# Norm weights as broadcast operands into the residual buffer, and one self-attention's loads without the wait for a clear

**Profiler page.** The page is one execution under the profiler, slowest core; times in us unless marked ns, Lnnn a source line. Parts: engine busy times, 40 slices in busy tenths (PEclk is TensorE's granted clock), DMA queues, the critical chain, the costliest instruction groups (busy, mean ns, idle before and its releaser), DMA issues. The chain is left out here.

```text
span 5699.7 us, 115909 instructions
## 1 busy us (share of the span) xinstructions
PE 4800.4 (84%) x39915; PEld 3002.5 (53%) x39915; DVE 3798.2 (67%) x8078; ACT 2764.8 (49%) x3520; POOL 1918.3 (34%) x1366
## 2 busy tenths in 40 slices
PE   5995999999999977339997299999999999999762
PEld 4663555555555545226665155555565565556431
DVE  5775787877777754756673566666666666666347
ACT  3441555555555542215554145555555555555435
POOL 1220000000000003324452246665666666665410
PEclk9996999999999987559998589999999999999886
DMA  1211313121121200447670134443443443444100
GB/s 59 62 46 41 74 38 73 38 66 46 51 61 37 71 5 0 93 96 171 159 175 4 26 98 104 103 104 99 102 102 100 103 103 103 103 104 100 28 4 15
DMA packets 318124, 423.18 MB, mean 74 GB/s; under 512 B 95109, under 2 KB 196362, under 8 KB 315530
## 3 DMA queue, kind: packets, MB, share of 16 engines
q1 hardware_dynamic: 316298, 409.38, 29.4%
q10 hardware_dynamic: 1280, 6.56, 0.5%
HBM read 160.55 MB, written 97.80 MB: 45 GB/s over the span
## 5 line engine op out<-in xcount | busy, mean ns | idle before, releaser
L1807 DVE TENSOR_REDUCE c_maxima<-c_psA 128x1 f32<-128x512 f32 (+1 forms) x3328 | 2075.7, 664 | 717.7 <-PE c_psA L1581 669.1
L1446 ACT ACTIVATE YT<-c_psS 128x1024 f32<-128x1024 f32 (+1 forms) x1664 | 1634.2, 1022 | 1293.7 <-PE c_psS L1607 640.0
L1581 PE MATMUL c_psA<-c_KS,c_QS 96*128 96x512 f32 (+1 forms) x4096 | 1251.6, 393 | 116.9 <-DVE c_KP L1784 51.8
L1362 POOL TENSOR_TENSOR c_sums<-c_sums,YT 128x1024 f32<-128x1024 f32 x448 | 1064.1, 2375 | 93.7 <-POOL c_sums L1362 77.4
L1581 PEld LDWEIGHTS c_psA<-c_KS,c_QS 96*128 96x128 f32 x4096 | 662.4, 191 | 542.7 <-issue 259.8
L1624 PE MATMUL c_psO<-YT,XO 128*32 128x256 f32 (+1 forms) x9984 | 770.3, 389 | 2.2 <-ACT YT L1446 1.8
L1611 PE MATMUL c_psS<-c_QS,c_KS 98*128 98x256 f32 (+1 forms) x3328 | 506.0, 290 | 8.1 <-issue 6.4
L1607 PE MATMUL c_psS<-c_QS,c_KS 98*128 98x512 f32 (+1 forms) x1664 | 495.4, 410 | 7.3 <-issue 7.0
L1611 PEld LDWEIGHTS c_psS<-c_QS,c_KS 98*128 98x128 f32 (+1 forms) x3328 | 443.7, 186 | 85.2 <-issue 41.4
L1624 PEld LDWEIGHTS c_psO<-YT,XO 128*32 128x32 f32 (+1 forms) x9984 | 234.4, 108 | 352.2 <-issue 240.8
L879 DVE TENSOR_REDUCE a_neg_max<-a_psA 128x2 f32<-128x512 f32 (+1 forms) x448 | 283.6, 685 | 114.2 <-PE a_psA L677 113.2
(11 more groups left out here) (285 smaller groups left out, 5910.2 us busy)
## 6 DMA issues: line engine op xcount, KB each, us to landing
c_KS<-c_KP SPq DMA_DIRECT2D x1536, 64.0 KB, 2.0
c_KS<-c_KP SPq DMA_DIRECT2D x768, 72.1 KB, 2.1
c_KS<-c_k_parts SPq DMA_DIRECT2D x48, 800.5 KB, 11.0
c_k_parts<-c_KP SPq DMA_DIRECT2D x16, 1601.0 KB
a_KS<-a_k_parts SPq DMA_DIRECT2D x48, 512.0 KB
a_QS<-a_q_parts SPq DMA_DIRECT2D x48, 512.0 KB
c_QS<-c_q_parts SPq DMA_DIRECT2D x192, 128.0 KB
c_q_parts<-c_QP SPq DMA_DIRECT2D x80, 256.0 KB
```

The costliest lines, as they stand in the source:

```text
L1362: nc.gpsimd.tensor_tensor(sums[:, :, :], before, E[:, (k * KT + q) % ER, :, :], ALU.add).then_inc(added, 1)
L1446: nc.scalar.activation(E[0:n, (k * KT + kt) % ER, :, :], psS[0:n, (k * KT + kt) % SR, :, :], ACT.Exp, scale=scale).then_inc(exped, 1)
L1581: ins = mm(psA[:, slot, j * n:j * n + n], QS[0:MAX_AT, slot_q, g if small else 0, hh, qt * P:qt * P + P], KS[0:MAX_AT, slot_k, g if small ...
L1807: nc.vector.tensor_reduce(maxima[:, qt, heads[0]:heads[0] + len(heads), c], src, AX.X, ALU.max).then_inc(free[job[0]], 1)
```

**Starting point.**

- median of 3 runs: 5709.03 us (5705.13 to 5713.48)
- profiled execution, its own time: 5701.58 us
- its span in the trace: 5699.7 us
- mean granted TensorE clock: 0.923 of full speed
- TensorE matmul busy: 4800.4 us (84%)
- VectorE busy: 3798.2 us (67%)
- ScalarE busy: 2764.8 us (49%)
- GpSimd busy: 1918.3 us (34%)

**Computes.**

```python
def _ln(x, g, b):
    m = jnp.mean(x, -1, keepdims=True)
    v = jnp.var(x, -1, keepdims=True)
    return (x - m) * jax.lax.rsqrt(v + 1e-05) * g + b

# layer 0: x = x + self- and cross-attention of layernorm(x), heads of 8; x = x + ternary feed-forward
# layer 1, on xx = layernorm(x), heads of 32:
x = _ln(xx, ln1_g, ln1_b)
x = x + _mha(x, x, ...)     # norms x twice (lnx, lny), self-attention, feed-forward inside
x = _ln(x, ln2_g, ln2_b)
x = x + _mha(x, ee, ...)    # cross-attention over the context, feed-forward inside
# then a quantized feed-forward
```

**Change tried.** The multiplication by the weight and the addition of the bias each become one instruction over four tiles, with the weight's row repeated by a broadcast operand. The addition writes straight into the residual buffer; the copy to it is gone, and the next norm reads its input there. In the second self-attention, SyncE, ScalarE and TensorE no longer wait for `cleared` ahead of loads, first evictions and projections; TensorE still waits for it before it scores. Where `small` is true nothing is changed.

```diff
-                sp.wait_ge(cleared, n_first)
                 if small:
+                    sp.wait_ge(cleared, n_first)
                     for dst, src in ((wq[:, :], w["wq"]), ...
...
-                sp.wait_ge(cleared, n_stacks)
+                if small:
+                    sp.wait_ge(cleared, n_stacks)
                 for u in range(2):
                     ring.take(UQ)
                     write_parts(q_parts, QP, q_written, u)
...
-                act.wait_ge(cleared, n_first)
+                if small:
+                    act.wait_ge(cleared, n_first)
                 for u in range(2):
...
-                act.wait_ge(cleared, n_values)
+                if small:
+                    act.wait_ge(cleared, n_values)
                 values_of(0)
...
                 pe.wait_ge(loaded, 16 * n_load)
-                pe.wait_ge(cleared, n_first)
+                if small:
+                    pe.wait_ge(cleared, n_first)
...
                             order.link_apart(norm[half].apply(dve, i * LN + k, zs[half], x[half]), r)
                             if g is not None:
-                                for t in range(HN):
-                                    ins = nc.vector.tensor_mul(zs[half][:, t, :], zs[half][:, t, :], gain[:, n_gain, 0, :])
-                                order.link(ins)
-                                for t in range(HN):
-                                    ins = nc.vector.tensor_add(zs[half][:, t, :], zs[half][:, t, :], gain[:, n_gain, 1, :])
-                                order.link_apart(ins, r)
-                            if keep is not None:
-                                nc.vector.tensor_copy(keep[:, bass.ds(i * TN + half * HN, HN), :], zs[half])
-                        x = zs
+                                over = [gain[:, n_gain, a, :].unsqueeze(1).to_broadcast([P, HN, C]) for a in range(2)]
+                                kept_in = keep[:, bass.ds(i * TN + half * HN, HN), :]
+                                order.link(nc.vector.tensor_mul(zs[half], zs[half], over[0]))
+                                order.link_apart(nc.vector.tensor_add(kept_in, zs[half], over[1]), r)
+                        x = zs if g is None else [keep[:, bass.ds(i * TN + half * HN, HN), :] for half in range(2)]
```

**Effect.** New time over old: 0.9962, so close to no change.

| | before | after |
|---|---|---|
| median of six runs | 5707.34 us (5704.83 to 5713.48) | 5685.12 us (5681.57 to 5690.88) |
| ratio | | 0.9962, 95% interval 0.9949 to 0.9975 |
| span of the profiled execution | 5699.7 us | 5682.6 us |
| mean granted TensorE clock | 0.923 | 0.924 |
| VectorE busy, instructions | 3798.2 us, 8078 | 3788.2 us, 7966 |

The kernel is faster by 22.2 us by the medians; the ratio's interval is 14 to 29 us. The 112 instructions that VectorE lost are 16 half-turns times seven: eight small multiplications and additions and a copy became two operations.

A forecast was written before the change was run, and what follows sets the result against it. The prediction took two serial stretches to set the pace: the norms, bound by VectorE, and the second self-attention's opening, waiting for weights. Savings of 12.8 and 8.0 us sum to 20.8 off 5709.0, giving 5688 us, range 5677 to 5699.

The forecast's parts named there:

- The norms as VectorE's own chain: Norms with weight and bias: a half-turn falls from 2.40 to 1.60 us, 16 halves, 12.8 us less, all on the path.
- A broadcast operand at the price of a full one: Norms' merged operations: a 128x512 operation with a broadcast operand costs 0.685 us, like an addition from SBUF.
- The rival in which it halves VectorE's rate: Norms: two operations of 1.37 us, 2.97 us a half, 9.1 us more; loads gain nothing; 5718 us; chance of slower 0.02.
- Merging and dropping the copy: Norms: eight operations of 128 columns become two of 512 and the copy goes, together 0.80 us less a half-turn.
- The loads: Second self-attention's opening: weight transfers start 8.4 us earlier at best, about when GpSimd enters the block; counted as 8.0 us.
- The rest follows in series.: Everything behind the changed stretches follows in series, so both savings come off whole: 20.8 us off 5709.0.

**Why the prediction was right in its sum, and where its terms were off.**

The main cause of the gain is that two chains on the critical path became shorter: VectorE's in two norms stages, by 5.8 us each, and the opening of the second self-attention, where the weight loads no longer wait behind VectorE's clear of 6.88 us, by 8.4 us. That is 20.0 us in the traces. The kernel went from 5707.34 to 5685.12 us, ratio 0.9962 (0.9949 to 0.9975). With the norms' part alone it took 11.4 us less (6.3 to 16.5), with the loads' part alone 6.3 us less (1.1 to 11.4); together 17.7 us, within the interval of the whole change, 14 to 29 us. The forecast was 20.8 us less: one of its two terms was 1.2 us too large and the other 0.4 us too small, so that the errors partly cancel.

- **The norms as VectorE's own chain.** The prediction took every microsecond that VectorE saves there to come off the path. It does: the first stage went from 86.84 to 81.05 us and the second from 62.93 to 57.16 us, 11.6 us in all, against 12.8 us forecast. The term was too large for two reasons. It priced a half-turn (one multiplication, one addition) after the change as two operations of 0.69 us and one wait of 0.23 us, 1.60 us. In the first stage the trace has two gaps, 0.13 us between the multiplication and the addition that needs it and 0.15 us behind the addition, and a half-turn takes 1.66 us. And it took the 2.40 us that a half-turn had cost in the first stage for both stages. In the second stage a half-turn had cost 2.32 us and takes 1.57 us, so that it saves 0.75 us there, where the first stage saves 0.74 us. Over the two whole stages, with 0.4 us lost at other places in them, the gain is 0.72 us a half-turn and not 0.80 us.
- **A broadcast operand at the price of a full one.** This was assumed, and holds: 691 to 694 ns for all 32 operations of 128x512, where an addition of two full operands in the kernel before took 682 to 692 ns. The rival in which it halves VectorE's rate would have shown 1.37 us. The Trainium skill, page "VectorE: DVE Perf Modes", section "The TRN2 errata — SBUF-src ops pay a fixed extra latency per instruction", gives an fp32 tensor_tensor addition (N+151)/0.96 ns, which is 691 ns for 512 columns. The median of 693 ns in the trace agrees, with the broadcast operand as well.
- **Merging and dropping the copy.** The prediction put them in one sum. With the copy put back alone a half-turn of the first stage took 1.98 us, between 2.40 us before and 1.66 us after: merging gives 0.42 us and dropping the copy 0.32 us. The copy itself had been busy for 0.43 us. The Trainium skill, page "VectorE: DVE Perf Modes", in the section on the TRN2 errata, says that one large tile pays a fixed latency once and many small ones each. The trace agrees: four additions of 128 columns took 0.90 us and one of 512 took 0.69 us.
- **The loads.** Forecast were 8.0 us: a start 8.4 us earlier, when GpSimd enters the block, less a little for a VectorE that is still clearing. The loads start 0.40 us ahead of GpSimd's first copy, 8.77 us earlier against it than before; their issue, from the first of the five to the last, then takes 5.18 us and not 4.82 us, and the first projection comes 8.4 us earlier. The clear ends at 2487.26 us, before VectorE's first work on the projections at 2489.60 us, so it hides whole. The part of the forecast that was held back for it was not needed.
- **"The rest follows in series."** The forecast counted on everything behind the changed stretches to take the time that it had taken. Over one execution it does not to the microsecond. The body of the second self-attention, with the same instructions, took 549.7 us before and 553.5 us after. The missing waits do not explain this: with the norms changed and the waits back it took 551.9 us, and without the waits, with the norms as before or with the copy back, 551.3 and 550.8 us. At its end the same 35 matmuls took 2.40 us at a granted clock of 1.00 in the kernel before, and 4.2 us at 0.50 in the four others, with the waits and without them. Why the clock was back in time only in the one profiled execution of before stays open, and so does whether other executions of before have it.
- **The medians' 22.2 us against the traces' 17.1 us.** The spans of the two profiled executions differ by the 20.0 us of the changed stretches, less 3.8 us in the body of the self-attention, and by 1.0 us in the second cross-attention and the feed-forward behind it. The medians of six runs average over such differences, and their interval of 14 to 29 us holds the 20.0 us. Stages that nobody changed can differ by more: the first norms stage of layer 1 began at 2395.5 us in the profiles of before and after, and at 2404.9 us in the one with the loads' part alone. What a change of 20 us is worth is therefore read from its stretches, or from many runs, not from two spans.

**What to carry to other kernels.**

Where VectorE sets the pace, a chain of short operations on one buffer is worth merging with a broadcast operand, and its last operation can write straight to where the result is kept. Price such a chain by starts, not by busy time, count each gap between dependent operations once, and read the time before in every stage that the change touches. A wait that guards one buffer should stand ahead of that buffer's first use: here it stood ahead of loads that never touch it, and cost 8.4 us, the clear of 6.88 us and the time until VectorE had begun it. Check a saving by the stretch that it touches, cut at the same instructions in both traces, since other stages move by several us from run to run (up to 9.4 us here).

**What the runs showed that was not expected.**

- The same body of the self-attention, 550 us of the same instructions, took between 549.7 and 553.5 us in five profiled executions of five kernels, and at its end the granted clock of the same group of matmuls (1.00 in one execution, 0.50 in four) was worth 1.84 us.
- Stages ahead of every change ended 9.4 us apart in two profiled executions (2395.50 and 2404.91 us to the first statistics of the first norms stage of layer 1); what moved them stays open.
- In the first norms stage the addition that writes to the residual buffer started 0.82 us after the multiplication, and the one that writes to the scratch buffer, in the kernel with the copy put back, 0.73 us after it. The destination alone does not decide it, as in the second norms stage the addition to the residual buffer started 0.73 us after, too. Eight register operations of 40 ns (ALU_OP) of the addition's line stand in VectorE's queue in the first stage, one for each half-turn, and none in the second; that they make the difference is not shown by a run of its own.
